# Context sums moved to ScalarE, low halves of the first weights moved about, logits by transposes, in a cross-attention and expert-FFN kernel

### What is the reference?

```python
def xattn(p, k_v, W_k, b_k, g, beta):           # p: LN(x) (4,512,512), k_v: ctx (4,512,128)
    kv = k_v @ W_k.T + b_k
    out = einsum('bij,bjd->bid', p, kv)
    sim = einsum('bid,bjd->bij', out, kv) * 512 ** -0.5
    sim = (sim - mean(sim)) * rsqrt(var(sim) + 1e-6) * g + beta
    return softmax(sim)

def ffn(x, Wg, Wu, Wd, Ga, Gb, Ua, Ub, Da, Db, Wr, temperature):   # 8 experts, F = 512, D = 512
    weights = router(einsum('btd,de->bte', x, Wr) / temperature)   # zone weights or top-2
    gate, up = einsum('btd,edf->ebtf', x, Wg), einsum('btd,edf->ebtf', x, Wu)
    # experts 0 and 1: + x @ Ga @ Gb and + x @ Ua @ Ub
    mid = silu(gate) * up
    out = einsum('ebtf,efd->ebtd', mid, Wd)                        # experts 0 and 1: + mid @ Da @ Db
    return einsum('bte,ebtd->btd', weights, out)

x = x + xattn(layernorm(x), ctx, ...)
x = x + ffn(layernorm(x), ...)
```

### What was edited?

The context's sums of batches 1 to 3 are taken by ScalarE as an accumulating copy in front of the centring, and `center_context(1)` moves ahead of the exponentials and of the first weight split. VectorE's statistics of x for tokens 256 to 511 move ahead of the statistics of the first scores. POOL makes the low halves of the first units one tile at a time, three of them behind added waits for the residual sums (`x2_ready`) or the normalised scores (`z_ready`); three of the eight tiles (up of unit 2, both of unit 3) are VectorE's. ScalarE's copies, splits and units are put in another order. The logits are turned by `transpose` with a 16 x 16 identity, and VectorE adds the two rows as it reads them.

```diff
--- before.py
+++ after.py
@@ -151,7 +151,7 @@
         half_less_center = sb("half_less_center", [P, 1])
         neg_ctx_sum = sb("neg_ctx_sum", [P, 1])
         wr_split = sb("wr_split", [P, KT, 2 * E], f32r)
-        fold = sb("fold", [2 * E, E])
+        small_ident = sb("small_ident", [2 * E, 2 * E])
         neg_half = sb("neg_half", [P, TT])
         below = sb("below", [P, E, E], mybir.dt.bfloat16)
         bn = sb("bn", [P, TT, 6])
@@ -229,6 +229,7 @@
         lora_added = sem("lora_added")
         w_hi_made = sem("w_hi_made")
         w_gu_ready = sem("w_gu_ready")
+        w_rest_ready = sem("w_rest_ready")
         w_d_ready = sem("w_d_ready")
 
         bn_done = [sem(f"bn_done{i}") for i in range(3)]
@@ -521,7 +522,7 @@
             nc.gpsimd.memset(ident[:, :], 0.0).then_inc(consts_made, 1)
             nc.gpsimd.memset(below[:, :, :], 1.0).then_inc(consts_made, 1)
             nc.gpsimd.memset(neg_half[:, :], -0.5).then_inc(consts_made, 1)
-            nc.gpsimd.memset(fold[:, :], 0.0).then_inc(consts_made, 1)
+            nc.gpsimd.memset(small_ident[:, :], 0.0).then_inc(consts_made, 1)
             nc.gpsimd.memset(zt[:, 0, :], 0.0).then_inc(zeros_made, 1)
             pool.wait_ge(consts_made, 4)
             nc.gpsimd.affine_select(out=ident[:, :], in_=ident[:, :], compare_op=ALU.not_equal, fill=1.0,
@@ -530,10 +531,8 @@
             nc.gpsimd.affine_select(out=below[:, :, :], in_=below[:, :, :], compare_op=ALU.is_gt, fill=0.0,
                                     base=0, pattern=[[1, E], [-1, E]], channel_multiplier=0).then_inc(masks_made, 1)
 
-            for i in range(2):
-                nc.gpsimd.affine_select(out=fold[:, :], in_=fold[:, :], compare_op=ALU.not_equal, fill=1.0,
-                                        base=-i * E, pattern=[[-1, E]], channel_multiplier=1).then_inc(masks_made, 1)
-                pool.wait_ge(masks_made, i + 3)
+            nc.gpsimd.affine_select(out=small_ident[:, :], in_=small_ident[:, :], compare_op=ALU.not_equal, fill=1.0,
+                                    base=0, pattern=[[-1, 2 * E]], channel_multiplier=1).then_inc(masks_made, 1)
             pool.sem_inc(lo_made, UNIT_CREDIT)
 
             def inverse_root(a, i):
@@ -560,15 +559,12 @@
                 nc.gpsimd.tensor_tensor(mid_lo[:, f, tokens], mid[:, f % 2, tokens], plain(mid_hi[:, f, tokens]),
                                         ALU.subtract).then_inc(lo_made, 1)
 
-            def first_gate_up_low_parts(pieces):
-
-                for f in pieces:
-                    cols = slice(f * P, (f + 1) * P)
-                    pool.wait_ge(w_hi_made, f + 1)
-                    for m in range(2):
-                        ins = nc.gpsimd.tensor_tensor(w_lo[:, m, :, cols], first_raw(m)[:, :, cols],
-                                                      plain(w_hi[:, m, :, cols]), ALU.subtract)
-                    ins.then_inc(w_gu_ready, 1)
+            def first_low_part(m, f):
+
+                cols = slice(f * P, (f + 1) * P)
+                pool.wait_ge(w_hi_made, f + 1)
+                return nc.gpsimd.tensor_tensor(w_lo[:, m, :, cols], first_raw(m)[:, :, cols], plain(w_hi[:, m, :, cols]),
+                                               ALU.subtract)
 
             def first_down_low_part(k):
 
@@ -584,11 +580,17 @@
                     pool.dma_start(xT_part[:, cols], x_spill[b, part, :, first * S:(first + 2) * S].bitcast(f32r)).then_inc(x_again[product], 16)
 
             half_inverse_root(0, 1)
-            first_gate_up_low_parts((0,))
+            pool.wait_ge(x2_ready, 2)
+            first_low_part(0, 0)
             half_inverse_root(0, 2)
             mean_shift(1, slice(0, 2))
+            first_low_part(1, 0).then_inc(w_gu_ready, 1)
             half_inverse_root(1, 1)
-            first_gate_up_low_parts((1, 2, 3))
+            pool.wait_ge(z_ready, 4)
+            first_low_part(0, 1)
+            first_low_part(1, 1).then_inc(w_gu_ready, 1)
+            pool.wait_ge(x2_ready, 4)
+            first_low_part(0, 2).then_inc(w_gu_ready, 1)
             half_inverse_root(1, 2)
             mean_shift(2, slice(2, 4))
             for f in range(FT):
@@ -651,8 +653,11 @@
 
             def center_context(a):
 
+                act.wait_ge(ctx_loaded, 16 * a + 16)
+                act.wait_ge(kv_mm, 2 * a)
+                nc.scalar.activation(ctx_centered, ctxT_sb, ACT.Copy, scale=-1.0, accum_out=neg_ctx_sum[:, 0:1])\
+                  .then_inc(ctx_sum_made, 1)
                 act.wait_ge(ctx_sum_made, a + 1)
-                reach(act, kv_mm, 2 * a)
                 nc.scalar.activation(ctx_centered, ctxT_sb, ACT.Identity, scale=float(S), bias=neg_ctx_sum[:, 0:1])\
                   .then_inc(ctx_centered_made, 1)
 
@@ -719,23 +724,24 @@
             copy_outT(0, tiles)
             act.wait_ge(const_loaded, 64)
             nc.scalar.activation(wr_split[:, :, 0:E], wr_sb[:, :, :], ACT.Copy).then_inc(wr_hi_made, 1)
+            center_context(1)
             exps(0, PAIRS[0])
+            copy_kv(1)
             act.wait_ge(gu_loaded, 32)
             split_gate_up(0, 0, first_raw)
-            center_context(1)
-            copy_kv(1)
             copy_kvT(1)
-            split_gate_up(0, 1, first_raw)
+            copy_outT(1, gate_up, (0,))
             for t in PAIRS[0]:
                 normalise(0, t, True, 1)
+            copy_outT(1, gate_up, (1,))
             for t in PAIRS[0]:
                 x_high_part(0, t, tiles[:, SIM_BANK[t], :])
-            copy_outT(1, gate_up)
-            for f in (2, 3):
+            for f in (1, 2):
                 split_gate_up(0, f, first_raw)
             exps(0, PAIRS[1])
-            for f in range(2):
-                unit(FIRST_HALF, f, FIRST)
+            unit(FIRST_HALF, 0, FIRST)
+            split_gate_up(0, 3, first_raw)
+            unit(FIRST_HALF, 1, FIRST)
             for t in PAIRS[1]:
                 normalise(0, t, True, 2)
             unit(FIRST_HALF, 2, FIRST)
@@ -981,9 +987,8 @@
                 nc.vector.scalar_tensor_tensor(var[:, i, pair], mv[:, pair, 1], scale, var[:, i if plus is None else plus, pair],
                                                ALU.mult, ALU.add).then_inc(var_ready[i], 1)
 
-            def context_sum(a):
-                dve.wait_ge(ctx_loaded, 16 * a + 16)
-                reach(dve, ctx_centered_made, a)
+            def first_context_sum():
+                dve.wait_ge(ctx_loaded, 16)
                 nc.vector.tensor_reduce(neg_ctx_sum[:, :], ctxT_sb, AX.X, ALU.add, negate=True).then_inc(ctx_sum_made, 1)
 
             def x_stats(a):
@@ -1049,8 +1054,8 @@
 
             def read_logits(a, banks):
                 dve.wait_ge(logits_mm, a + 1)
-                nc.vector.tensor_scalar(z[:, :, :], banks[:, 3, 0:TT * E].rearrange("p (t e) -> p t e", t=TT),
-                                        1.0, None, ALU.mult).then_inc(logits_read, 1)
+                nc.vector.tensor_reduce(z[:, :, :], banks[:, 3, 0:TT * 2 * E].rearrange("p (t h e) -> p t e h", t=TT, h=2),
+                                        AX.X, ALU.add).then_inc(logits_read, 1)
 
             def router(a):
 
@@ -1111,22 +1116,17 @@
                                                    rw[:, bass.ds((b * TT + t) * E + s, 1)], tile_of(b, t),
                                                    ALU.mult, ALU.add).then_inc(acc_done, 1)
 
-            def split_gate_up(g, f, src):
-
+            def first_low_part(m, f):
                 cols = slice(f * P, (f + 1) * P)
-                dve.wait_ge(w_hi_made, g * 5 + f + 1)
-                for m in range(2):
-                    ins = nc.vector.tensor_tensor(w_lo[:, m, :, cols], src(m)[:, :, cols], plain(w_hi[:, m, :, cols]),
-                                                  ALU.subtract)
-                ins.then_inc(w_gu_ready, 1)
-
-            def split_down(g, src):
-                dve.wait_ge(w_hi_made, g * 5 + 5)
-                nc.vector.tensor_tensor(w_lo[:, 2, :, :], src(2), plain(w_hi[:, 2, :, :]), ALU.subtract)\
-                  .then_inc(w_d_ready, 1)
-
-            def raw(m):
-                return w_raw[:, m, :, :]
+                dve.wait_ge(w_hi_made, f + 1)
+                return nc.vector.tensor_tensor(w_lo[:, m, :, cols], first_raw(m)[:, :, cols], plain(w_hi[:, m, :, cols]),
+                                               ALU.subtract)
+
+            def first_gate_low_part(f):
+                first_low_part(0, f)
+
+            def first_up_low_part(f):
+                first_low_part(1, f).then_inc(w_rest_ready, 1)
 
             def lora_a_low_part(job):
 
@@ -1246,7 +1246,7 @@
                   .then_inc(lora_b_split_done, 1)
 
 
-            context_sum(0)
+            first_context_sum()
             dve.wait_ge(ctx_sum_made, 1)
             nc.vector.tensor_scalar(ctx_centered, ctxT_sb, float(S), neg_ctx_sum[:, 0:1], ALU.mult, ALU.add)\
               .then_inc(ctx_centered_made, 1)
@@ -1261,13 +1261,12 @@
```

(22 more changed lines are left out.)

### What does the profiler show before the change?

One profiled execution on the slowest core, in us unless ns is written; L12 is line 12 of the kernel. 1 busy time (PEld: TensorE's weight loads), 2 busy tenths in 40 slices (PEclk: granted clock), 3 DMA queues, 4 the chain that ended last, 5 costly groups with the idle time before them and its releaser, 6 DMA issues.

```text
span 1062.4 us, 12255 instructions
## 1 busy us (share of the span) xinstructions
PE 1045.8 (98%) x4696; PEld 856.8 (81%) x4696; DVE 712.2 (67%) x1212; ACT 447.8 (42%) x647; POOL 55.4 (5%) x66
## 2 busy tenths in 40 slices
PE   7899999999999999999999999999999999999998
PEld 5777878887888888888888888788888888888887
DVE  6779587968485765848477684938556474837544
ACT  3663442555253344425334344524434442524430
POOL 2621111100000000000000000000000000000000
PEclk9999999999999999999999999999999999999999
DMA  9401104145142241514225446212021121112012
GB/s 319 130 10 40 80 1 179 40 139 159 38 138 54 90 118 60 159 50 133 57 94 184 136 143 214 63 40 74 26 80 41 60 60 58 42 40 73 27 40 80
DMA packets 88667, 94.73 MB, mean 89 GB/s; under 512 B 4384, under 2 KB 62880, under 8 KB 87712
## 3 DMA queue, kind: packets, MB, share of 16 engines
q1 hardware_dynamic: 87456, 90.73, 27.0%
q0 software_dynamic: 864, 3.15, 1.0%
q10 hardware_dynamic: 288, 0.07, 0.0%
HBM read 76.63 MB, written 17.30 MB: 88 GB/s over the span
## 4 chain that ended last, share of the span: by engine, by line
PE 89%; DVE 5%; ACT 2%; issue 2%; DMA 1%; POOL 1%; SPq 0%; DVEq 0%; POOLq 0%
PE gate_up L1592 16%; PE gate_up L1593 16%; PE gate_up L1594 16%; PE tiles L1479 10%; PE tiles L1480 10%; PE tiles L1481 10%; PE gate_up L1550 2%; PE gate_up L1551 2%; PE gate_up L1556 2%; DMA first_raw_all<-in_wu_dram 1%; PE tiles L1515 1%; DVE mids_lo L1241 1%; POOL w_lo L569 1%; PE gate_up L1487 1%; DVE xacc L1215 1%
## 5 line engine op out<-in xcount | busy, mean ns | idle before, releaser
L1592 PE MATMUL gate_up<-xT_hi,piece_hi 128*128 128x512 f32 x448 | 174.9, 390 | 1.1 <-DVE mids L1202 0.6
L1479 PE MATMUL tiles<-wd_hi,mids_hi 128*128 128x512 f32 x448 | 174.4, 389 | 0.4 <-DVE mids_lo L1241 0.4
L1594 PE MATMUL gate_up<-xT_lo,piece_hi 128*128 128x512 f32 x448 | 174.3, 389 | 0.0
L1593 PE MATMUL gate_up<-xT_hi,piece_lo 128*128 128x512 f32 x448 | 174.3, 389 | 0.0
L1480 PE MATMUL tiles<-wd_lo,mids_hi 128*128 128x512 f32 x448 | 174.3, 389 | 0.0
L1481 PE MATMUL tiles<-wd_hi,mids_lo 128*128 128x512 f32 x448 | 174.3, 389 | 0.0
L1215 DVE SCALAR_TENSOR_TENSOR xacc<-tiles,rw,xacc 128x512 f32<-128x512 f32 x112 | 78.0, 750 | 139.0 <-PE tiles L1481 139.0
L1163 DVE TENSOR_TENSOR piece_lo<-piece,piece_hi 128x1024 fp32r<-128x1024 f32 x112 | 118.2, 1097 | 28.6 <-ACT piece_hi L791 27.2
L1592 PE MATMUL gate_up<-tx_hi,piece_hi 128*128 128x512 f32 x336 | 130.8, 389 | 0.0
L1593 PE MATMUL gate_up<-tx_hi,piece_lo 128*128 128x512 f32 x336 | 130.7, 389 | 0.0
L1594 PE MATMUL gate_up<-tx_lo,piece_hi 128*128 128x512 f32 x336 | 130.7, 389 | 0.0
(11 more groups left out here) (172 smaller groups left out, 1419.6 us busy)
## 6 DMA issues: line engine op xcount, KB each, us to landing
piece<-in_wg_dram SPq DMA_DIRECT2D x40, 256.0 KB, 3.2
piece<-in_wu_dram SPq DMA_DIRECT2D x40, 256.0 KB, 3.3
wd_raw<-in_wd_dram SPq DMA_DIRECT2D x10, 1024.0 KB, 5.1
piece<-merged SPq DMA_DIRECT2D x32, 256.0 KB, 3.2
merged<-lora_w SPq DMA_DIRECT2D x6, 1024.0 KB, 4.3
x_back<-x_spill SPq DMA_DIRECT2D x9, 512.0 KB, 5.2
wd_raw<-merged SPq DMA_DIRECT2D x4, 1024.0 KB, 5.4
out_dram<-xacc SPq DMA_DIRECT2D x16, 256.0 KB, 4.1
```

What stands on the lines that cost most here:

```text
L1479: nc.tensor.matmul(dst, w_h, x_h, start=first, stop=False)
L1592: nc.tensor.matmul(dst, w_h, x_h, start=first and kt == 0, stop=False, skip_group_check=True)
L1593: nc.tensor.matmul(dst, w_l, x_h, start=False, stop=False, skip_group_check=True)
L1594: ins = nc.tensor.matmul(dst, w_h, x_l, start=False, stop=last and kt == 1, skip_group_check=True)
```

### How long did it take before?

| | |
|---|---|
| time, median of 3 | 1064.21 us (1063.29 to 1064.3) |
| the profiled execution's own time | 1064.18 us |
| its span in the profile | 1062.4 us |
| TensorE (PE) busy | 1045.8 us, 98% |
| VectorE (DVE) busy | 712.2 us, 67% |
| ScalarE (ACT) busy | 447.8 us, 42% |
| GpSimd (POOL) busy | 55.4 us, 5% |
| chain that ended last | PE 89%, DVE 5%, ACT 2%, issue 2% |

### What did the forecast say?

TensorE was taken to bound the kernel from about 80 us on, with waits on other engines only in the first hundred microseconds. Forecast 1064.2 - 3.5 (start) - 1.3 (the rest, net) = 1059.4 us, range 1057.6 to 1061.9.

### Faster or slower?

The kernel needs nearly the same time, 0.37% less.

The changed kernel took 1060.71 us, median of 6 runs (1057.22 to 1060.93), against 1064.07 for the kernel before (6 runs, 1063.29 to 1064.47): ratio 0.9963, 95% interval 0.9953 to 0.9974, or 3.4 us less. The profiled execution took 1060.91 us, its span is 1059.2. Of the six runs, one took 1057.22 at a mean granted clock of 1.000; the others took 1060.37 to 1060.93 at 0.996 to 0.998.

A forecast was written before the change was run, and what follows sets the result against it.

The forecast's parts named there:

- the start of the kernel: First hundred microseconds, where other engines cause TensorE's waits: 3.5 us gained.
- everything later: Shorter logits in four batches, less ScalarE's later sums: 1.3 us net gained.
- The logits: TensorE, each batch: 8 products of about 0.12 us become four transposes, saving 0.5 us, times four 2 us.
- The context moves early, its x doesn't: Batch 1's start: context products at about 17 instead of 20.95 us; x lands near 21.7, TensorE idles before it.
- The lower clock: Idle time before batch 1's products with x may bring back clock 0.51, costing up to 1.7 of 2.7 us.
- the mean shift: Start: with normalisation and transposes some 3.5 us earlier, so first unit near 27 instead of 30.17 us: 3 us.
- the wait for POOL's low halves: Units after the first: the 1.26 us wait mostly goes, against about 2 us of low halves added to VectorE.
- ScalarE's sums: Later batches: the sums add 0.9 us twice where ScalarE's slack is small.
- The feared delay: Added waits delay POOL's low halves of units 2 and 3, longer ScalarE holds up units: 1066 us; slower 0.04.

### Why was the prediction right in direction and range, and where it missed?

The forecast was 1059.4 us, 4.8 less than before, with 3.5 us from the start of the kernel and 1.3 from everything later. Measured were 1060.71, 3.4 less: within the range of 1057.6 to 1061.9, and faster as forecast. The parts came out otherwise: the start brought about half of its 3.5 us, and not through an earlier first unit, by which it had been summed up. That the total still fell within the range is partly luck.

**The main cause of the 3.4 us is two separate savings: the shorter logits, 1.7 us, and the early context of batch 1, 1.6 us.** The kernel before with the logits alone took 1062.17 us; with the logits and the early context (the centring and the copy of kv behind it), and nothing else of the change but ScalarE's sums, 1060.56; the whole change 1060.71. Put back singly in the changed kernel, the logits cost 1.74 us (1062.45) and the late context 1.6 (1062.33). By the ratios to the kernel before beside each run, which allow for different chips, the logits come to 1.7 and 2.2 us and the early context to 2.0 and 2.3; each ratio is known to about 1 us, so both are clear of nothing, but not told apart in size.

The early context pays because the context's products no longer stand between the gap and the products with x. Between the changed kernel and the one with the centring moved back, that takes 3.57 us off the path; x, which lands 0.70 us after the point where the late context would let TensorE start, and the lower clock on the products with x, 1.45 us, take 2.15 of it back. The first unit starts 1.41 us earlier, 30.43 against 31.84.

**The logits.** The prediction said that eight products of about 0.12 us become four transposes, 0.5 us less a batch and 2 us in all. Right: a set went from 0.98 to 0.35 us on TensorE, the lead grew by 0.7 us with each of the first three, and the fourth didn't reach the end of the span. The Trainium skill, "TensorE: Matmul & The Clock Gate", Terms, gives trn2's transpose mode as four times faster for fp32; here the small 16-row case gained 2.8 times, 0.98 to 0.35 us, with half the instructions.

**The context moves early, its x doesn't.** The prediction had the context's products at about 17 us (they came at 16.66), and x of batch 1 as the next limit at 21.7 (22.42, 0.7 us later). Right but for that. The wait of 4.0 us for the context became one of 3.8 us for x, since the queue was full (DMA share 1.05) until 24.3 us.

**The lower clock: the term that was mis-sized.** The prediction said that the new idle time "may" bring back the lower clock and cost "up to 1.7 of the 2.7 us", and then put the first unit at 27 us all the same, with 3.5 us of gain for the start. Measured: the products with x took 6.30 us at a clock of 0.50 to 0.54, against 3.62 at 1.00, so the price was 2.7 us, and the first unit started at 30.43, not earlier than before (30.17). With four useless products in the gap the clock stayed at 1.00, the products with x took 3.72 us, the first unit started at 27.40, and the kernel took 1058.65 us; that is the start which the prediction had summed up. The one run of the changed kernel that kept the full clock by itself took 1057.22. The step that failed was to count the first unit's start as if the clock held, right behind the sentence that doubted it. The Trainium skill, "TensorE: Matmul & The Clock Gate", HAM oscillation, tells of a kernel in which each DMA wait between short bursts of products throttles the array again, and advises to do the products of all pieces before waiting, or to make the bursts larger. By that rule the products with x run slow behind the gap of 3.85 us, and the trace agrees: 6.30 us instead of 3.62.

**Less for VectorE, and the low halves.** The prediction had the mean shift 3.5 us earlier (3.2 measured) and took this for a part of the first unit's gain; and it took most of the wait for POOL's low halves for won. In the measured kernel the mean shift wasn't on the path: the transposes waited for the slow products with x. Of the waits, two of 0.5 us for POOL's low halves stood where the kernel before had 0.46 us for VectorE's low part of x and 1.08 for its mid. With POOL's and VectorE's lists left as before, the time was the same, 1060.56 us. The lists do matter once the clock is kept: with the gap filled, the kernel took 1058.65 us with the rearranged lists and 1060.58 without, 1.9 us by the medians (0.0016 of the time, 1.7 us, by the ratios). And the kept clock matters only with them: with the old lists the fill brought nothing, 1060.58 against 1060.56. So two limits lay close together, and the forecast's 3.5 us needed both of them gone.

**ScalarE's sums.** The prediction charged 0.7 us for them in the later batches. No run had them alone, so their price wasn't measured by itself; but the two savings add up to the whole with nothing left over. And the lead in the traces grew by 0.7 us from each batch's router to the next with the sums on ScalarE, and by 0.6 us in the kernel with the logits alone, whose sums are VectorE's. So the charge was too high, if there was one.

**The feared delay** by POOL's added waits (1066 us) didn't come: TensorE waited 0.5 us for a low half, twice.

What stays open is how the profile of the kernel before fits in. It started its first unit at 30.17 us, sooner than the changed kernel, and then needed 18.4 us to the router's product (48.6 us). In the profiles with the logits alone, with the context late, with logits and early context, and in the changed kernel it is 17.0 us each time. The kernel before lost the time in its units: its third one waited 1.08 us for VectorE's mid, and the weight load beside it is put down to POOL's low half. It had started on the context at 20.95 us, behind a weight split that began at 19.02; with the logits alone, which has the same lists of ScalarE and VectorE up to there, the split waited for the weights until 20.24, the context's products began at 22.05 and the first unit at 31.34, and the router's product at 48.3. So the start differs by about a microsecond between these two executions, in step with the landing of the weights. The changed kernel with the old logits, too, reached the router at 46.2 us in an execution that was 1.1 us under its median. One profile a kernel can't say how often either limit binds.

### What carries over to other kernels?

An earlier producer only moves the wait if the next operand's transfer lands later: before summing up the gain, look up the landing of every operand of the next step, not only of the one that the change speeds up. Ask of each gap that a change moves what TensorE will run right behind it, since that work pays for the gap a second time in the lower clock; here, filling the gap with useless products brought 2.1 us, but nothing where another limit stood close behind. And a part that shows no effect may be hidden behind another limit: take that limit away once, here by the fill, before the part is called worthless.

### What did the hardware show that was not expected?

- Whether the lower clock is granted behind the same gap varies from run to run. The changed kernel has a gap of 3.8 us: five of six runs had a mean clock of 0.996 to 0.998 and one had 1.000 and was 3.5 us faster than the median. Its variant with the old logits had one in eleven, the kernel with logits and early context none in five, and the two variants with a late context none in 22. The kernels with the filled gap had 1.0 in all of their ten runs.
- The stretch at the lower level varied too: the 16 instructions of the products with x took 6.30, 5.41 and 5.10 us in three kernels with the gap unfilled (3.85, 4.22 and 4.59 us long, so the longer gap wasn't the dearer one), and 3.72 in both of the filled ones.
- VectorE and POOL slow each other on fp32 operations of two tensors. In the changed kernel VectorE's low half took 1.81 us beside POOL's pair of 2.54 us:

```profile
31.46 2.54 POOL L566 TENSOR_TENSOR w_lo<-first_raw_all,w_hi 128x512 fp32r<-128x512 f32 x2 [6.06 <-ACT w_hi L634]
...
32.73 1.81 DVE L1122 TENSOR_TENSOR w_lo<-first_raw_all,w_hi 128x512 fp32r<-128x512 f32 x1
```

  In the filled kernel the same VectorE instruction took 0.68 us, and there POOL's pair took 3.07, and VectorE's residual sum behind it 1.57 us, where the changed kernel's took 0.75 without POOL. Which of the two pays differs from one overlap to the next.

```profile
28.43 3.07 POOL L566 TENSOR_TENSOR w_lo<-first_raw_all,w_hi 128x512 fp32r<-128x512 f32 x2 [3.49 <-ACT w_hi L634]
...
29.70 0.68 DVE L1122 TENSOR_TENSOR w_lo<-first_raw_all,w_hi 128x512 fp32r<-128x512 f32 x1
...
30.48 1.57 DVE L1040 SCALAR_TENSOR_TENSOR xacc<-zt,rsum,xacc 128x512 f32<-128x512 f32 x1
```
